# Second feed-forward: the rounding floor inside VectorE's sums for every x tile and every h tile, and on GpSimd for h tiles 8 to 10

## The edit

For x of tiles 8 to 11 and h of tiles 8 to 11, one VectorE instruction makes max(magic, 1.5 * MAGIC) + y, and `at_least_one_step` is left out. As magic itself then stays below the floor, the code must floor it again: for x VectorE makes the whole code (max and subtract), GpSimd keeps the scaling alone; for h of tiles 8 to 10 GpSimd writes max(magic, floor) to hq and then subtracts the sum from it; for h of tile 11 VectorE makes the code of all 704 columns. The semaphore counts follow. The first feed-forward stays as it was.

```diff
@@ -361,10 +361,22 @@
 
         def x_steps(i):
 
-            return 3 * i - min(i, CURVED_X)
+            return 3 * i - min(i, CURVED_X) - max(i - TILES, 0)
+
+        def h_steps(i):
+
+            return 2 * i - max(i - TILES, 0)
 
         def at_least_one_step(dve, magic):
             return dve.tensor_scalar(magic, magic, 1.5 * MAGIC, None, ALU.max)
+
+        def rounded(dve, to, magic, y):
+
+            return dve.scalar_tensor_tensor(to, magic, 1.5 * MAGIC, y, ALU.max, ALU.add)
+
+        def code_of(dve, to, magic, sum_):
+
+            return dve.scalar_tensor_tensor(to, magic, 1.5 * MAGIC, sum_, ALU.max, ALU.subtract)
 
 
         def turns_of(j):
@@ -567,10 +579,11 @@
             i = k + 2
             if within(i):
 
-                pool.wait_ge(xcodes_ready, i + 1)
-                if before(k):
-                    pool.wait_ge(xT_ready, k + 1)
-                pool.tensor_tensor(xq[:, par], x_magic[:, par], f_xn[:, par], ALU.subtract).then_inc(xcode_ready, 1)
+                if base == 0:
+                    pool.wait_ge(xcodes_ready, i + 1)
+                    if before(k):
+                        pool.wait_ge(xT_ready, k + 1)
+                    pool.tensor_tensor(xq[:, par], x_magic[:, par], f_xn[:, par], ALU.subtract).then_inc(xcode_ready, 1)
                 pool.wait_ge(xcode_ready, i + 1)
                 pool.tensor_tensor(blocks(xq[:, par], FP4_BLOCK), blocks(xq[:, par], FP4_BLOCK),
                                    spread(scale[:, odd, NBH:NBH + NBX], FP4_BLOCK), ALU.mult).then_inc(xq_ready, 1)
@@ -578,15 +591,26 @@
             i = k - 1
             if within(i):
 
-                pool.wait_ge(hcodes_ready, i + 1)
-                if before(k - 3):
-                    pool.wait_ge(hT_ready, 2 * (k - 2))
-
                 a = BANK if i == LAST else 0
                 cols = slice(a, F)
-                pool.tensor_tensor(hq[:, odd, cols], h_magic[:, odd, cols], h[:, odd, cols], ALU.subtract)\
-                    .then_inc(hcode_ready, 1)
-                pool.wait_ge(hcode_ready, i + 1)
+                if i < TILES:
+                    pool.wait_ge(hcodes_ready, i + 1)
+                    if before(k - 3):
+                        pool.wait_ge(hT_ready, 2 * (k - 2))
+                    pool.tensor_tensor(hq[:, odd, cols], h_magic[:, odd, cols], h[:, odd, cols], ALU.subtract)\
+                        .then_inc(hcode_ready, 1)
+                elif i != LAST:
+                    if before(k - 3):
+                        pool.wait_ge(hT_ready, 2 * (k - 2))
+                    pool.wait_ge(habs_ready, i + 1)
+                    pool.tensor_scalar(hq[:, odd, cols], h_magic[:, odd, cols], 1.5 * MAGIC, None, ALU.max).then_inc(last_hq, 1)
+                    pool.wait_ge(last_hq, i - TILES + 1)
+                    pool.wait_ge(hcodes_ready, i + 1)
+                    pool.tensor_tensor(hq[:, odd, cols], hq[:, odd, cols], h[:, odd, cols], ALU.subtract).then_inc(hcode_ready, 1)
+                if i != LAST:
+                    pool.wait_ge(hcode_ready, i + 1)
+                else:
+                    pool.wait_ge(last_hq, LAST - TILES + 1)
                 pool.tensor_tensor(blocks(hq[:, odd, cols], FP4_BLOCK), blocks(hq[:, odd, cols], FP4_BLOCK),
                                    spread(scale[:, odd, a // FP4_BLOCK:NBH], FP4_BLOCK), ALU.mult).then_inc(hq_ready, 1)
             others(3)
@@ -604,7 +628,7 @@
             par, odd = k % 2, (k + 1) % 2
             hi_, xi = k - 1, k + 2
             is_h, is_x = within(hi_), within(xi)
-            hch, xch = Chain(dve, h_chain, hi_, 2), Chain(dve, x_chain, xi, 3, x_steps(xi))
+            hch, xch = Chain(dve, h_chain, hi_, 2, h_steps(hi_)), Chain(dve, x_chain, xi, 3, x_steps(xi))
             others(1)
             if within(k + 3):
@@ -673,10 +697,18 @@
             others(6)
             if is_x:
                 dve.wait_ge(xabs_ready, xi + 1)
-                if xi >= CURVED_X:
-                    xch.step(at_least_one_step(dve, x_magic[:, par]))
-                xch.last()
-                dve.tensor_tensor(f_xn[:, par], x_magic[:, par], f_xn[:, par], ALU.add).then_inc(xcodes_ready, 1)
+                if base > 0:
+                    xch.last()
+                    rounded(dve, f_xn[:, par], x_magic[:, par], f_xn[:, par]).then_inc(xcodes_ready, 1)
+                    dve.wait_ge(xcodes_ready, xi + 1)
+                    if before(k):
+                        dve.wait_ge(xT_ready, k + 1)
+                    code_of(dve, xq[:, par], x_magic[:, par], f_xn[:, par]).then_inc(xcode_ready, 1)
+                else:
+                    if xi >= CURVED_X:
+                        xch.step(at_least_one_step(dve, x_magic[:, par]))
+                    xch.last()
+                    dve.tensor_tensor(f_xn[:, par], x_magic[:, par], f_xn[:, par], ALU.add).then_inc(xcodes_ready, 1)
             if base > 0 and is_h and within(k):
                 h_product(k)
             if not within(k + 1):
@@ -684,15 +716,21 @@
             others(2)
             if is_h:
                 dve.wait_ge(habs_ready, hi_ + 1)
-                hch.step(at_least_one_step(dve, h_magic[:, odd]))
-                hch.last()
-                dve.tensor_tensor(h[:, odd], h_magic[:, odd], y_of(hi_), ALU.add).then_inc(hcodes_ready, 1)
+                if hi_ >= TILES:
+                    hch.last()
+                    rounded(dve, h[:, odd], h_magic[:, odd], y_of(hi_)).then_inc(hcodes_ready, 1)
                 if hi_ == LAST:
+                    dve.wait_ge(hcode_ready, LAST)
                     dve.wait_ge(hcodes_ready, hi_ + 1)
-                    dve.wait_ge(hT_ready, 2 * (k - 2))
-                    dve.tensor_tensor(hq[:, odd, 0:BANK], h_magic[:, odd, 0:BANK], h[:, odd, 0:BANK], ALU.subtract)\
-                       .then_inc(last_hq, 1)
-                    dve.wait_ge(last_hq, 1)
+                    if before(k - 3):
+                        dve.wait_ge(hT_ready, 2 * (k - 2))
+                    code_of(dve, hq[:, odd, 0:F], h_magic[:, odd], h[:, odd]).then_inc(last_hq, 1)
+                elif hi_ < TILES:
+                    hch.step(at_least_one_step(dve, h_magic[:, odd]))
+                    hch.last()
+                    dve.tensor_tensor(h[:, odd], h_magic[:, odd], y_of(hi_), ALU.add).then_inc(hcodes_ready, 1)
+                if hi_ == LAST:
+                    dve.wait_ge(last_hq, LAST - TILES + 1)
                     dve.tensor_tensor(blocks(hq[:, odd, 0:BANK], FP4_BLOCK), blocks(hq[:, odd, 0:BANK], FP4_BLOCK),
                                       spread(scale[:, odd, 0:BANK // FP4_BLOCK], FP4_BLOCK), ALU.mult).then_inc(last_hq, 1)
             others(3)
...
@@ -810,7 +848,7 @@
                 act.wait_ge(f_mv_ready, k + 4)
                 if before(k + 1):
 
-                    act.wait_ge(xq_ready, k + 2)
+                    act.wait_ge(xcode_ready if base > 0 else xq_ready, k + 2)
                 act.activation(f_xn[:, odd], X[:, place(k + 3), :], ACT.Identity, scale=-1.0,
                                bias=f_mv[:, odd, 0:1]).then_inc(centred_ready, 1)
             others(4)
...
@@ -881,7 +919,7 @@
         def h_turn_pe(pe, i):
             for n, (tiles, bank) in enumerate(h_parts(i)):
                 if i == LAST and n == 0:
-                    pe.wait_ge(last_hq, 2)
+                    pe.wait_ge(last_hq, LAST - TILES + 2)
                 else:
                     pe.wait_ge(hq_ready, i + 1)
                 if i - 2 >= TILES:
@@ -891,7 +929,7 @@
 
                     pe.wait_ge(gu_used, LAST)
                     if i > TILES:
-                        pe.wait_ge(h_chain, 2 * (LAST - 1) + 1)
+                        pe.wait_ge(h_chain, h_steps(LAST - 1) + 1)
                 turn(pe, bank, [hq[:, i % 2, tile(t)] for t in range(tiles.start, tiles.stop)]).then_inc(hT_ready, 1)
 
         def h_rest_pe(pe, i):
...
```

More of the change, by code:

```diff
@@ L737, in h_magnitude @@
                 if within(k - 1):
-                    act.wait_ge(h_chain, 2 * (k - 1) + 1)
+                    act.wait_ge(h_chain, h_steps(k - 1) + 1)
                     magnitude(act, y_of(k - 1), h_magic[:, odd]).then_inc(habs_ready, 1)
@@ L862, in last_gate_up_pe @@
             elif a == 2 * BANK:
-                pe.wait_ge(h_chain, 2 * (LAST - 2) + 1)
+                pe.wait_ge(h_chain, h_steps(LAST - 2) + 1)
             m = gate_up(pe, LAST, a, x_lows=LAST + 1 if a == 0 else 0)
@@ L1017, in ffn_pe @@
                 if before(k - 2) and base > 0:
-                    pe.wait_ge(h_chain, 2 * (k - 2) + 1)
+                    pe.wait_ge(h_chain, h_steps(k - 2) + 1)
                 if starting:
```

## The program it belongs to

```python
def fp4_quant_dequant(x):                       # blocks of 16 along the last dim
    scale = max(max|block| / 6, 1e-12)
    xn = x / scale
    q = GRID[searchsorted(MID, |xn|)] * sign(xn) * scale   # GRID 0 .5 1 1.5 2 3 4 6
ffn(x) = fp4(h) @ fp4(w_down).T,  h = silu(fp4(x) @ fp4(w_gate).T) * (fp4(x) @ fp4(w_up).T)

x = x + 0.5 * ffn(layernorm(x))
x = x + mamba2_and_mlp(layernorm(x))
x = x + 0.5 * ffn(layernorm(x))                 # the second feed-forward
```

## Baseline

| | |
|---|---|
| median of 3 runs | 240.83 us (lowest 240.25) |
| profiled execution, its time | 240.47 us |
| its span on the slowest core (core 1) | 238.7 us |
| spans of the 8 cores | 236.9 to 238.7 us |
| busy, whole span: TensorE, VectorE, ScalarE, GpSimd | 207.6, 181.3, 157.0, 142.2 us |
| chain of waits, whole span | TensorE 57%, VectorE 14%, ScalarE 14%, GpSimd 8% |
| x, difference on GpSimd (L573, 128x256), mean | 0.719 us |
| h, scaling on GpSimd (L590, 128x704), mean | 1.390 us |
| h, sum on VectorE (L689, 128x704), mean, from 195 us on | 0.892 us |
| granted TensorE clock on core 1 | 0.993 |

### Profiler output for the unedited kernel

One profiled execution on the slowest core, in us unless ns is written; L12 is line 12 of the kernel. 1 busy time (PEld: TensorE's weight loads), 2 busy tenths in 40 slices (PEclk: granted clock), 3 DMA queues, 4 the chain that ended last, 5 costly groups with the idle time before them and its releaser, 6 DMA issues.

```text
span 238.7 us, 3802 instructions; the slowest of 8 cores (236.9 to 238.7 us)
## 1 busy us (share of the span) xinstructions
PE 207.6 (87%) x1251; PEld 169.1 (71%) x1251; DVE 181.3 (76%) x404; ACT 157.0 (66%) x344; POOL 142.2 (60%) x212
## 2 busy tenths in 40 slices
PE   0069699799999997999997899999898998988975
PEld 0058587588898886977675446767698997777975
DVE  2998879978898668476988856787857377799881
ACT  2468787587778779579777778573374557645642
POOL 3388768965787844694797666864615022535660
PEclk9999999999999999799999999999999999999999
DMA  6999600000000000000000000000000000000001
GB/s 171 272 293 338 128 8 1 1 0 3 0 0 3 1 0 0 4 0 0 0 3 0 22 1 0 3 1 0 4 0 0 3 0 0 3 1 0 0 25 66
DMA packets 6611, 8.08 MB, mean 34 GB/s; under 512 B 2560, under 2 KB 4736, under 8 KB 6592
## 3 DMA queue, kind: packets, MB, share of 16 engines
q1 hardware_dynamic: 6592, 7.84, 11.5%
HBM read 7.19 MB, written 0.52 MB: 32 GB/s over the span
## 4 chain that ended last, share of the span: by engine, by line
PE 57%; DVE 14%; ACT 14%; POOL 8%; issue 5%; DMA 2%; DVEq 0%; POOLq 0%
PE gu L317 5%; PE gu L318 5%; PE hT_ps L327 4%; PE gu L322 4%; PE hT_ps L1582 3%; PE xd L318 3%; PE xd L317 3%; PE xd L322 3%; PE hT_ps L334 2%; POOL hq L587 2%; PE gu L1207 2%; PE gu L1572 2%; PE gu L1211 2%; POOL hq L590 2%; PE gu L1208 2%
## 5 line engine op out<-in xcount | busy, mean ns | idle before, releaser
L317 PE MATMUL gu<-gu_hi,f_xT_hi 128*128 128x512 f32 (+1 forms) x70 | 27.6, 394 | 0.0
L318 PE MATMUL gu<-gu_lo,f_xT_hi 128*128 128x512 f32 (+1 forms) x70 | 26.3, 375 | 0.0
L587 POOL TENSOR_TENSOR hq<-h_magic,h_room 128x704 f32<-128x704 bf16 (+1 forms) x12 | 18.0, 1503 | 13.8 <-DVE h_room L689 13.8
L322 PE MATMUL gu<-gu_hi,f_xT_lo 128*128 128x512 f32 (+1 forms) x72 | 21.2, 376 | 0.0
L573 POOL TENSOR_TENSOR xq<-x_magic,f_xn 128x256 f32<-128x256 bf16 x12 | 8.6, 719 | 20.4 <-DVE f_xn L679 20.3
L327 PE MATMUL gu<-ident,wq 128*128 128x128 f32 x23 | 4.3, 317 | 14.6 <-POOL wq L455 14.0
L317 PE MATMUL xd<-dn_hi,hT_hi 128*128 128x256 f32 x60 | 16.9, 304 | 0.0
L590 POOL TENSOR_TENSOR hq<-hq,scale 128x704 f32<-128x704 f32 (+1 forms) x12 | 16.1, 1344 | 0.9
L318 PE MATMUL xd<-dn_lo,hT_hi 128*128 128x256 f32 x60 | 16.1, 290 | 0.0
L317 PEld LDWEIGHTS gu<-gu_hi,f_xT_hi 128*128 128x128 f32 x70 | 13.2, 188 | 2.2 <-ACT gu_lo L491 0.4
L318 PEld LDWEIGHTS gu<-gu_lo,f_xT_hi 128*128 128x128 f32 x70 | 13.2, 189 | 1.5
(11 more groups left out here) (364 smaller groups left out, 754.1 us busy)
## 6 DMA issues: line engine op xcount, KB each, us to landing
in_raw<-in_L_attn_in_proj_w SPq DMA_DIRECT2D x1, 1160.0 KB, 12.7
w<-in_gate_up SPq DMA_DIRECT2D x3, 384.0 KB, 6.2
X<-in_L_attn_x SPq DMA_DIRECT2D x4, 256.0 KB, 8.8
fc_raw<-in_L_attn_fc_w SPq DMA_DIRECT2D x1, 1024.0 KB, 15.5
pj_raw<-in_L_attn_proj_w SPq DMA_DIRECT2D x1, 1024.0 KB, 16.9
w<-in_L_ffn_w_down SPq DMA_DIRECT2D x2, 352.0 KB, 10.1
out_raw<-in_L_attn_out_proj_w SPq DMA_DIRECT2D x1, 512.0 KB, 13.4
out_x<-X SPq DMA_DIRECT2D x4, 128.0 KB, 1.7
```

Of the source, the lines that this page charges most:

```text
L317: pe.matmul(out, w_hi, m_hi, start=start, stop=False, skip_group_check=shared)
L318: return pe.matmul(out, w_hi, m_lo, start=False, stop=False, skip_group_check=shared)
L322: return pe.matmul(out, w_lo, m_hi, start=False, stop=stop, skip_group_check=shared)
L587: pool.tensor_tensor(hq[:, odd, cols], h_magic[:, odd, cols], h[:, odd, cols], ALU.subtract)\
```

## Timing with the edit

The edit cost 2.2% of the run time.

The changed kernel takes 246.16 us (median of four) against 240.75 us before: ratio 1.0217, 95% interval 1.019 to 1.0244. It is slower by about 5.4 us; 2% lies inside the interval. One of the four executions of each kernel (265.25 us after, 259.7 us before) ran with a lower clock on a whole die, and the ratio is made without these two; the other three of the changed kernel took 245.53 to 246.30 us.

The account below looks back on a forecast made before the run. TensorE's stream, with three stops for GpSimd, was taken to set the end; 0.25 + 0.3 + 0.35 + 0.25, about 1.15 us less at the last turn, led to 239.7 us, between 238.6 and 240.9 us.

Parts of the forecast that it names:

- The path: Second feed-forward: TensorE sets the end, stopping for GpSimd 0.88 us (x 10), 0.61 us (h 8) and 1.40 us (h 10).
- The gain on x: x of tile 10: some 0.5 us earlier on the path to the 0.88 us stop, 0.25 us surviving VectorE's extra work.
- Tile 11 kept pace: Tile 11 was to keep pace, as it loses its floor and its longer code costs 0.2 us.
- the term for GpSimd's third pass over h: h tiles on GpSimd: extra pass about 1.0 us, at most 1.54, beside VectorE's 0.89 us sum, so 0.1 us seen.
- The way to the other side: GpSimd's floor takes 2 us or more, each h leaves GpSimd 0.3 us later, and the kernel takes about 241.5 us.
- the saved 0.37 us: VectorE's saving for each h tile: 0.34 us, or 0.37 us with the gap between two instructions.

## Afterwards

### Why the prediction was wrong

The forecast was 239.7 us, a gain of half a per cent; it came out 5.4 us slower.

- **The path was read rightly.** The prediction said that TensorE sets the end and waits for GpSimd three times: for x of tile 10, and for h of tiles 8 and 10. The same three stops carry the result; one of 0.7 us for h of tile 9 is new, on the cores where the clock holds until there.
- **The gain on x had the right sign, but was put too low.** It was to be about 0.25 us after VectorE's extra work, read from x of tile 10 alone. With the floor of h of tiles 8 to 10 undone, and x and tile 11 changed, the kernel took 239.87 us against 240.62, 0.7 us less. The stop for x of tile 10 fell from 0.88 to 0.42 us, and the x tiles before it gave about 0.4 us more. Tile 11 kept pace as forecast in that run: the stage from the turn of h of tile 10 to the end stayed at 9.9 us.
- **The step that failed is the term for GpSimd's third pass over h.** It was put at about 1.0 us, with a bound of 1.54 us from a two-input operation, and was to run beside VectorE's sum of 0.89 us, so that 0.1 us would be seen. It measured 2.6 to 2.7 us, of which about 0.68 us is waiting for that very sum, as it fell to 1.98 us when it was started behind the sum. So the bound was false (one input was no cheaper than two), and so was the overlap: the floor of h of tile 8 ended 1.85 us after the sum. The difference that follows it also grew, from 1.54 to 1.69 us, now that it reads two float32 inputs. The stops for h of tiles 8 and 10 went from 0.61 and 1.40 us to 2.35 and 3.51 us. With this part alone the kernel took 246.60 us: it is the main cause and the whole of the loss, with what the clock takes (below) as its consequence.
- **The pass was counted as a delay and not as load.** GpSimd needs 5.8 us per h tile instead of 2.9. Between the ends of h of tile 8 and h of tile 10 it had been idle for 3.9 of 9.74 us. On the cores where the clock held there, it now works through all of 12.16 us, of which some 1.8 us is its operations (two floors and the last scaling) being held up by VectorE's sums. So this stage grew by 2.4 us by GpSimd alone, on top of the 1.7 us of the stage before it.
- **The way to the other side was named, but priced too low.** With a floor of 2 us or more each h was to leave GpSimd 0.3 us later, and the kernel was to take about 241.5 us. By the prediction's own terms it is more: 2 us less the sum of 0.89 and the saved 0.37 us is 0.7 us per tile.
- **The clock had no term at all.** Behind the longer stops TensorE is granted a mean of 0.66 and 0.70 of its clock, behind the second one on all eight cores and behind the first on four. With TensorE kept busy through both stops by idle transposes it was 1.00 and the kernel took 243.93 us, so 2.2 us of the loss is the clock.

On the collision, the Trainium skill says in "SBUF — State Buffer", section "Who interferes with whom", that a VectorE instruction with two SBUF inputs contends with a GpSimd instruction that reads SBUF, as its second input comes through the read interface that they share. The trace agrees: the sum with both inputs in SBUF went to 1.30 us beside GpSimd's scaling, and VectorE's product of h, whose second input lies in PSUM, began 0.02 us after a scaling and kept its 0.89 us, the scaling its 1.38.

On the floor's price the Trainium skill's "GPSIMD Engine Reference", section "Engine selection", calls one-input work on GpSimd roughly line-rate. The measurement differs and decides: 1.98 us for 704 columns from bf16 to float32 with the sum out of the way, against 1.39 us for the two-input scaling.

### What to carry to other kernels

Before work goes to another engine in the hope of overlap, find a row of the very form (operation, types, width) on that engine, and if none exists, let the bad case have the larger chance; then ask which operands both engines read at that moment. Add the new pass to the engine's work per tile as well, and compare the sum with the length of the stage: once the idle time there is used up (3.9 us here), every further microsecond is seen. A slower producer also costs more than its excess where TensorE's stop is followed by a lower clock. Of a change that joins several moves, time the moves apart: here one cost 6 us and the others gave 0.7 us.

### What the runs showed of the hardware that was not expected

- GpSimd's maximum of a bf16 row of 704 against a constant, written as float32, takes 1.97 to 2.00 us with the sum out of the way; its float32 scaling with two inputs takes 1.39 us, and VectorE's floor in bf16 takes 0.34 us.
- VectorE operations with two SBUF inputs and GpSimd operations that read SBUF hold each other up: the one that began second took longer by the overlap less 0.13 to 0.15 us. A sum of 0.88 us that began 0.55 us before GpSimd's scaling ended took 1.30 us; a code of 0.89 us that began 1.16 us before GpSimd's scaling ended took 1.90 us; a floor of 1.98 us that began 0.81 us before the sum ended took 2.66 us; a scaling of 1.38 us that began 0.68 us before the sum ended took 1.92 us. The lost time stands in the profile as a longer operation, not as idle time before it.
- The stops of 0.61 and 1.40 us cost no clock on any core. Behind those of 2.35 and 3.51 us the mean clock over 5 us was 0.66 and 0.70 on the slowest core, and with the stops filled by transposes it was 1.00. A stop of the same length need not cost the same on every core: behind the 2.35 us the clock fell on four of the eight cores and held on the others, whose next stage was 1.2 us shorter. The Trainium skill's "TensorE: Matmul & The Clock Gate", Part 1, describes a gate with two levels that depends on how busy the engine has been; the trace agrees, with products of the same shape every 0.21 and every 0.12 us.
